# The low part of a tile's up weights: one subtraction of 512 columns, or four of 128, in a mixture-of-experts stage

## What was changed

The subtraction over all 512 columns of a tile's up weights becomes a loop of four subtractions over 128 columns each. Its inputs, its output and the waits around it stay; the semaphore is raised, as before, by the subtraction for the rows that follows.

```diff
                     dve.wait_ge(whi_done, s + 1)
-                    v.tensor_tensor(wup_lo[:, u % 2, :], w01[:, bass.ds(expert[u], 1), :, :]
-                                    .rearrange("p o a m -> p (o a m)"), wup_hi[:, u % 2, :].bitcast(F32), ALU.subtract)
+                    weights = w01[:, bass.ds(expert[u], 1), :, :].rearrange("p o a m -> p (o a m)")
+                    for k in range(4):
+                        part = slice(k * P, (k + 1) * P)
+                        v.tensor_tensor(wup_lo[:, u % 2, part], weights[:, part], wup_hi[:, u % 2, part].bitcast(F32),
+                                        ALU.subtract)
                     dve.wait_ge(xhi_done, s + 1)
```

## The program it belongs to

```python
def _L0_ffn_ref(x, wg, w0, w1, wo):
    E, K, M = (16, 2, 256)
    gate_logits = jnp.einsum('bsd,de->bse', x, wg)
    top_vals, top_idx = jax.lax.top_k(gate_logits, K)
    top_w = jax.nn.softmax(top_vals.astype(jnp.float32), axis=-1).astype(x.dtype)
    dense_w = jnp.sum(jax.nn.one_hot(top_idx, E, dtype=x.dtype) * top_w[..., None], axis=-2)
    out = jnp.zeros_like(x)
    for e in range(E):
        h = jax.nn.silu(x @ w0[e]) * (x @ w1[e])
        out = out + dense_w[..., e:e + 1] * (h @ wo[e])
    return out
...
x = x + _L0_conv_ref(_ln_c(x), ...)
t = _to_tokens(x)
t = t + _L0_ffn_ref(_ln_t(t), L0_ffn_wg, L0_ffn_w0, L0_ffn_w1, L0_ffn_wo)
x = _from_tokens(t, x)
```

## The kernel as it stood

| | |
|---|---|
| median time | 607.58 us (606.92 to 607.9) |
| the profiled execution: its time, its span | 609.94 us, 608.2 us |
| granted TensorE clock, mean | 0.969 |
| PE busy | 550.9 us (91%) |
| DVE busy | 459.8 us (76%), 1384 instructions |
| ACT busy | 379.3 us (62%) |
| POOL busy | 433.4 us (71%) |
| L1024, the operation that is changed | 113 times, 691 ns each, 78.0 us |
| L1027, the other low part | 113 times, 418 ns each, 47.2 us |
| L1031, the product | 113 times, 688 ns each, 77.7 us |
| L506, the scatters of results | 154 and 72 times, 1006 and 1035 ns each |

### Profiler output for the unedited kernel

How to read it: one execution, slowest core, us unless ns; L and a number is a source line. 1 busy time by engine, 2 the same in 40 slices (tenths; PEclk the granted TensorE clock), 3 DMA queues, 4 the chain that set the end, 5 groups by cost and what they waited for, 6 DMA issues and landing times.

```text
span 608.2 us, 13344 instructions
## 1 busy us (share of the span) xinstructions
PE 550.9 (91%) x4013; PEld 469.3 (77%) x4014; DVE 459.8 (76%) x1384; ACT 379.3 (62%) x1047; POOL 433.4 (71%) x443
## 2 busy tenths in 40 slices
PE   7899998888898887766799999999999999999992
PEld 6555555555555555556799999999999999999991
DVE  4489999999999999968466666667686767677763
ACT  2256565555555555441577777777777777777760
POOL 4006777777777777777777777777777777777775
PEclk8999999999999998988799999999999999999996
DMA  6799111111111111111953333363655546463767
GB/s 164 211 316 324 50 54 50 48 53 48 53 53 53 48 52 49 54 54 50 225 158 100 107 107 104 100 208 100 186 168 170 186 148 202 135 223 100 245 210 266
DMA packets 50787, 79.56 MB, mean 131 GB/s; under 512 B 13408, under 2 KB 34656, under 8 KB 50624
## 3 DMA queue, kind: packets, MB, share of 16 engines
q1 hardware_dynamic: 36384, 51.24, 28.7%
q0 software_dynamic: 13504, 27.88, 13.6%
q10 hardware_dynamic: 864, 0.00, 0.1%
HBM read 40.69 MB, written 38.41 MB: 130 GB/s over the span
## 4 chain that ended last, share of the span: by engine, by line
PE 58%; DVE 28%; issue 7%; ACT 3%; POOL 1%; DMA 1%; DVEq 1%; POOLq 0%; SPq 0%; ACTq 0%
PE pair L1228 27%; PE pair L1238 16%; DVE acc_x L732 9%; PE pair L1221 4%; PE pair L1116 4%; ACT h L555 3%; DVE mk L749 3%; PE pair L1107 3%; DVE idx L779 2%; DVE mk L739 2%; DVE top L775 1%; DVE xpad L716 1%; PE pair L1208 1%; POOL result L506 1%; DVE acc_x L756 1%
## 5 line engine op out<-in xcount | busy, mean ns | idle before, releaser
L490 POOL DMA_INDIRECT sent<-rows,slot x192 | 193.4, 1007 | 99.2 <-issue 55.1
L506 POOL DMA_INDIRECT result<-yb,acc_x x154 | 154.9, 1006 | 46.9 <-issue 46.3
L1031 DVE TENSOR_TENSOR acc_x<-xpad,pair 128x512 f32<-128x512 f32 x113 | 77.7, 688 | 88.5 <-ACT xpad L655 86.2
L1228 PE MATMUL pair<-xT_hi,wup_hi 128*128 128x256 f32 x452 | 137.6, 304 | 0.0
L1228 PE MATMUL pair<-xT_hi,wup_lo 128*128 128x256 f32 x452 | 128.3, 284 | 0.0
L1228 PE MATMUL pair<-xT_lo,wup_hi 128*128 128x256 f32 x452 | 128.3, 284 | 0.0
L1107 PE MATMUL pair<-xpad,tap_diag 128*128 128x392 f32 x320 | 115.1, 507 | 13.8 <-DVE xpad L716 13.8
L1238 PE MATMUL pair<-wo_sb,acc_x 128*128 x904 | 119.0, 274 | 0.6 <-DVE acc_x L1031 0.6
L1238 PEld LDWEIGHTS pair<-wo_sb,acc_x 128*128 128x128 f32 x904 | 110.3, 191 | 0.8 <-issue 0.8
L1107 PEld LDWEIGHTS pair<-xpad,tap_diag 128*128 128x128 f32 x320 | 59.0, 192 | 60.1 <-DVE xpad L716 22.8
L655 ACT ACTIVATE xpad<-pair 128x512 f32<-128x512 f32 x113 | 67.5, 597 | 56.2 <-PE pair L1228 53.3
(11 more groups left out here) (195 smaller groups left out, 820.8 us busy)
## 6 DMA issues: line engine op xcount, KB each, us to landing
rows<-result SPq DMA_DIRECT2D x14, 768.0 KB
acc_x<-sent SPq DMA_DIRECT2D x77, 130.0 KB, 2.1
xres<-in_x SPq DMA_DIRECT2D x16, 392.0 KB, 3.7
out_x<-h SPq DMA_DIRECT2D x7, 768.0 KB
padrow<-sent SPq DMA_DIRECT2D x36, 130.0 KB, 2.1
w<-in_L_ffn_w SPq DMA_DIRECT2D x2, 2048.0 KB, 12.6
sent<-rows,slot POOLq DMA_INDIRECT x192
result<-yb,acc_x POOLq DMA_INDIRECT x154, 2.5
```

Source lines behind the costliest of these rows:

```text
L490: g.indirect_dma_start(out=sent, out_offset=bass.IndirectOffsetOnAxis(ap=to[:, t, c:c + 1], axis=0), in_=from_[:, t, c, :], in_offset=None ...
L506: g.indirect_dma_start(out=result, out_offset=bass.IndirectOffsetOnAxis(ap=xd[v][:, h, P + 1:P + 2].bitcast(I32), axis=0), in_=yb[v][:, h, ...
L1031: v.tensor_tensor(hh[:, (u - 1) % 2, :], sg[:, (u - 1) % 2, :], upP[(u - 1) % 2][:, 1, :], ALU.mult).then_inc(h_done, 1)
L1228: ins = t_.matmul(upP[k][:, c // 2, c % 2 * PAIR:(c % 2 + 1) * PAIR], wp[:, k, chunk], xp[:, k, :, :].rearrange("p h n -> p (h n)"), start ...
```

## Forecast, written ahead of the run

The prediction took GpSimd's scatters, some 10 us behind, to set the end; VectorE's added time and 0 to 3 us on TensorE summed to 0 us on the path, plus a few tenths for instruction streams: 607.8 us, range 606.4 to 610.2 us.

## On the chip

New time over old: 1.0044, so close to no change.

The changed kernel took 609.48 us, the median of 20 runs (606.94 to 611.67), against 607.04 us for the kernel before in 20 runs beside it (605.26 to 608.37). The ratio is 1.0044, with a 95% interval of 1.003 to 1.0057: slower by some 2.4 us. The executions of most kernels here fall into two groups some 2 us apart (before: 8 of 20 at 605.26 to 606.11 us and 12 at 606.92 to 608.37 us; changed: 3 at 606.94 to 607.04 us and 17 at 608.9 to 611.67 us), so a median moves with the share of each: from lower group to lower group the medians are 1.5 us apart, from upper to upper 1.8 us.

A forecast was written before the change was run, and what follows sets the result against it.

The forecast's parts named there:

- VectorE's own cost: Four subtractions of 128 columns instead of one of 512 on VectorE: 0.23 us more per pair, some 26 us over 113 pairs.
- No loss in most steps: In most steps VectorE has 0.90 us idle before its product (L1031), so nothing of the added time reaches TensorE.
- Up to 0.2 us in each of 14 steps with sums, 0 to 3 us in all: Where VectorE also adds up results (L989), up to 0.2 us per step may pass to TensorE, 0 to 3 us over the stage.
- The room of 0.27 us: In steps with sums, low parts end at 446.02 and TensorE's transposes come at 446.29: about 0.27 us left.
- TensorE doesn't set the end: GpSimd's scatters end last, so two or three us lost on TensorE leave the end where it is: 0 us on the path.
- The lag of 10 us: Last result made at 592.51, last scatter starts at 602.68: GpSimd some 10 us behind, a lag that TensorE's loss would only shorten.
- The rival of slow issue, 1 us or more per pair: Four register-addressed operations issue slowly, adding 1 us or more per pair: about 615 us; chance 0.22 for slower by over 0.2%.
- the central case: 0 us on the path, a few tenths for longer instruction streams: 607.8 us, chance 0.70 for within 0.2%.

## Looking back

### Why the prediction was right in its range and wrong about the end

The change costs 2.4 us (607.04 to 609.48 us, ratio 1.0044, interval 1.003 to 1.0057), and its main cause is that in some eight steps of the stage VectorE's low parts are the last thing TensorE waits for. There the 0.21 us that four subtractions take more than one goes straight into TensorE's pair stage (from the silu of pair 2 to that of pair 112), and from there into the end. In the profiled executions the pair stage is 1.2 us longer (with GpSimd's last ten scatters left out) and 1.9 us longer (the changed kernel itself) than in unsplit kernels. With the four pieces only at the first and the last pair of each round of twelve, where the low parts are late, the kernel was some 1.5 us slower; its pair stage had 289.34 us, as long as with four pieces everywhere (289.29 and 289.99 us), and with the pieces at the ten inner pairs alone it had 287.82 us, no longer than without any (288.19 and 287.92 us). With eight subtractions of 64 columns for every pair the kernel was 4.8 us slower, with a pair stage of 292.22 us, and it lost in places of the same kind only: behind the additions of results and at the heads of rounds.

**VectorE's own cost: right.** The prediction put 0.23 us more on each pair, from a line through the durations of 512 and 256 columns less the overlap. The trace has 0.81 against 0.60 us from start to start, 0.21 us.

**No loss in most steps: right.** It said that 0.90 us of idle time before VectorE's product would take the addition. The idle time fell to 0.69 us, and with eight pieces to 0.42 us, and in neither kernel did TensorE lose anything in those steps.

**Up to 0.2 us in each of 14 steps with sums, 0 to 3 us in all: right as a range, with two sizes off.** There are twelve such steps, two in a row in each of six rounds (two additions more lie behind the last pair), and the loss is 0.14 to 0.22 us in six of them (1.15 us): only the first of two pays, since in the second TensorE has 0.44 us of other work, transposes of results, ahead of the next pair. The room of 0.27 us, read as the end of the low parts (446.02) to the start of the transposes (446.29), wasn't room. The weight loads of the transposes started 0.12 us after the low parts ended, and the transposes ended 0.56 us after them, before the change (446.02 to 446.58 us) and with it (447.70 to 448.26 us) alike: the step hung on the low parts already, so it could take up nothing. The heads of the rounds were missing from the sum: there VectorE loads its table of experts first and has no room either. Against the kernel before, the three traces with four pieces at the heads lose 0.35 to 0.64 us there, nearly all of it in the first two of the nine heads.

**TensorE doesn't set the end: this is the step that failed.** The prediction said that GpSimd's scatters, which ran without a wait and some 10 us behind, would end last, so that 2 or 3 us on TensorE would only shorten the lag and 0 us would reach the end. The profiled execution did end on GpSimd. But by how much? SyncE's last store of output went out at 602.88 us there. In the changed kernel it went out at 606.24 us and the span ended at 609.4 us, 3.2 us later; the same 3.2 us behind 602.88 us give 606.1 us, and the span was 608.2 us. GpSimd was last by only 2 us, in one execution of 609.94 us, longer than 64 of the 65 timed ones of this kernel (605.14 to 609.97 us). In the changed kernel's execution GpSimd's last scatter started at 599.93 us, even earlier than the 602.68 us before, and the stores were last. In the timed runs it is the branch of the stores that decides: with GpSimd's last ten scatters left out of the kernel before, 12.7 us of its work, the time was the same (607.4 against 607.63 us, ratio 1.0001, interval 0.9987 to 1.0016). The lag of 10 us therefore sheltered nothing. The last store hangs on the last sums of VectorE and through them on the last pairs. The last silu came 2.41 us later in the trace (591.90 against 589.49 us), 1.80 us of it lost in the pair stage and 0.61 us there when the stage began; that this is also the difference of the medians is chance. The term that the prediction wrote as 0 us is the loss of TensorE, whole.

**The rival of slow issue, 1 us or more per pair: did not happen.** Four operations with an address in a register issue 0.20 us apart, and eight 0.14 us apart; nothing near 1 us per pair.

The predicted 607.8 us and its range (606.4 to 610.2 us) hold the measured 609.48 us, at the upper end, but by the width and not by the central case. The chance of 0.22 for slower by over 0.2% was too low: a row of the trace showed a term of 0 to 3 us on TensorE, and a single execution's last link was enough to strike it out.

The pair stages of the two traces with four pieces everywhere are 1.2 and 1.9 us longer, while the medians are 2.4 us apart. Most of this gap is the mix of executions. They fall into a lower and an upper group: 605.26 to 606.11 us (8 of 20) and 606.92 to 608.37 us before, 606.94 to 607.04 us (3 of 20) and 608.9 to 611.67 us with the change. From group to group the medians are 1.5 and 1.8 us apart, close to what the pair stages lose; with the pieces at the first and the last pair of a round alone they are 1.2 us above those before in both groups, and the pair stage is 1.3 us longer. Of all 65 runs of the kernel before 19 lie in the lower group, so 8 of 20 is a high draw; that the change itself moves the share isn't shown, nor excluded. The same goes for the kernel with the pieces at the ten inner pairs, 0.9 us slower in its runs (interval 0.1 to 1.6 us) with nothing lost in its pair stage: its upper group is 0.1 us above that of the kernel before. Some of the two groups is seen in the traces: the stage of pairs begins at 298.56 to 298.84 us in three executions that took 605.97 to 607.22 us, and at 301.30 to 301.91 us in the four that took 608.54 to 613.06 us.

What isn't settled is why some executions reach the stage of pairs some 3 us earlier, and why the work behind the last pair takes 13.39 to 14.41 us, without order by kernel.

### What to carry to other kernels

Splitting an operation of an engine with spare time costs nothing where the spare time is, and its full price in each step where it is not: look for the fullest step of a loop, not for the mean (here six steps and a few heads of rounds out of 113 pay it all). An engine that never waits and lags behind is only then the end when it stands well behind the other branches: lay the ends of the branches beside each other, and when they are 2 us apart in one execution, take both as possible ends. Set an operation's readiness against the start of its reader in a step where the reader surely isn't held up: the gap there is the full margin. Where the reader's first piece starts at the same short distance behind the operation whenever that one moves, there is none. And where the runs of a kernel fall into groups, compare group with group before a few tenths are put down to a change.

### What the runs showed of the hardware

- Being held up costs TensorE more than the wait that the chain shows. Two transposes last 0.38 us in a free step and 0.43 us in a held-up one, but in the free step they add only 0.22 us to the chain, as they start before the down matmuls ahead of them are done. With the change they start after a wait of 0.07 us and add all 0.43 us (447.83), and with eight pieces, after a wait of 0.35 us (448.79), the same. The Trainium skill says (TensorE: Matmul & The Clock Gate, "Step-by-step: what each phase is for") that TensorE pulls weight loads ahead of matmuls that are still running. The trace agrees: in the free step the load starts at 444.94 us, 0.28 us before the down matmuls end. In the kernel the wait for the low parts stands ahead of the transposes, and there their load starts only 0.12 us after the low parts end (446.14 and 447.82 us). No run moved that wait to try this by itself.
- VectorE's price for one more instruction in a row is 0.07 us: 0.60 us for one of 512 columns, 0.81 us for four of 128 and 1.09 us for eight of 64, from start to start, with three and seven instructions more.
- GpSimd's scatter of a result tile takes 0.97 us and 0.30 us of issue when nothing disturbs it, but the mean of the 72 scatters of one kind was 976 to 1098 ns in these seven traces. GpSimd's last scatter started at 602.68 us before and at 599.93 us with the change, so its end moves by several us from one execution to the next.
